# A linear-attention and ternary-FFN kernel: a new order of setup, and value tiles taken out of PSUM by ScalarE

### Which function is being tuned?

```python
xn = layernorm(x)                                   # x: 4 x 2048 x 512
q, k, v = split(xn @ w_qkv.T)                       # 16 heads of 32
fm = lambda z: exp(z @ rf.T / 8 - norm(z))          # 64 random features
kv = fm(k).T @ v                                    # sums over the 2048 rows of a batch
s = (fm(q) @ kv) / (fm(q) @ sum(fm(k)) + 1e-6)
s = s @ w_out.T + b_out
tern = lambda W: sign(W) * min(round(abs(W) / (mean(abs(W)) + 1e-6)), 1)
h = layernorm(gelu(xn @ tern(W_fc).T)) * ln_w + ln_b   # width 2048
out = x + s * silu(h @ tern(W_proj).T)
```

### What was edited?

The key weights are loaded first, and each weight part gets its own scale. For the keys the largest value is found in two halves and combined across partitions by a TensorE transpose, a VectorE maximum and a TensorE product with ones, in place of a GpSimd reduction over all four weights at once. For the values, the queries and the output weight ScalarE sums squares into `mq` instead of VectorE taking maxima. The first key tile is started with the first half of the key weights; the parts of the values are made in that tile, and those of the queries and of the output weight in the next. The ternary weights come one tile later than before: ScalarE writes the sign of (weight + threshold), and one VectorE step each, `make_ternary`, finishes them; `make_negative` is gone. The LayerNorm rows are made around the first feed-forward tile. In all sixteen key tiles `v_out` is on ScalarE, and the three products of `project_v` are taken in another order. Blank lines are left out of the diff.

```diff
+            def load_part(c):
+                sp.dma_start(region[c].rearrange("p (k n) -> p k n", k=KD), w_qkv[:, c * D:(c + 1) * D].rearrange(
+                    "(k p) n -> p k n", p=P)).then_inc(ld[c], 16)
+            load_part(1)
...
+            load_part(2)
+            load_part(0)
             sp.dma_start(region[3].rearrange("p (k n) -> p k n", k=KD),
                          w_out.rearrange("(k p) n -> p k n", p=P)).then_inc(ld[3], 16)
...
-            for t in range(TB):
-                load_x(t + 1)
-                if t == 0:
-                    for i, c in enumerate((1, 2, 0, 3)):
-                        sp.wait_ge(v_wlo, i + 1)
-                        sp.dma_start(region[c], w_fc[c * P:(c + 1) * P, :]).then_inc(ld[c], 16)
-                if t == 2:
-                    for c in range(4):
-                        sp.wait_ge(v_tern, c + 1)
-                        sp.dma_start(region[c].rearrange("p (j n) -> p j n", j=4), w_proj[4 * c * P:4 * (c + 1) * P, :]
-                                     .rearrange("(j p) n -> p j n", p=P)).then_inc(ld[c], 16)
-            sp.wait_ge(v_abc, 2)
+            def load_fc(i):
+                c = ORDER[i]
+                sp.wait_ge(v_wlo, i + 2)
+                sp.dma_start(region[c], w_fc[c * P:(c + 1) * P, :]).then_inc(ld[c], 16)
...
+            def load_proj(i):
+                c = ORDER[i]
+                sp.wait_ge(v_tern, i + 1)
+                sp.dma_start(region[c].rearrange("p (j n) -> p j n", j=4), w_proj[4 * c * P:4 * (c + 1) * P, :]
+                             .rearrange("(j p) n -> p j n", p=P)).then_inc(ld[c], 16)
...
+            load_fc(0)
+            load_fc(1)
+            load_x(2)
+            load_fc(2)
+            load_fc(3)
+            load_x(3)
+            load_proj(0)
+            load_proj(1)
+            load_proj(2)
+            load_x(4)
+            load_proj(3)
             for b in range(B):
                 row(b, b == B - 1)
...
             def layer_norm_rows():
-                pe.wait_ge(v_tern, 8)
-                pe.wait_ge(v_ssb, TB)
-                for j in range(NJ):
-                    i = mm(small[0:6, :], lnp[:, j, :], wpj[:, j, :], j == 0, j == NJ - 1)
-                i.then_inc(pe_ab, 1)
-                for h in range(2):
-                    pe.wait_ge(v_ab if h == 0 else v_abc, 1)
-                    mm(small[:, :], pick[:, h, :], ab6, True, True).then_inc(pe_abc, 1)
-                pe.wait_ge(v_abc, 2)
+                pe.wait_ge(ld_pick, 16)
+                pe.wait_ge(v_ab, 1)
+                for h, o in enumerate((small, tbank)):
+                    mm(o[:, :], pick[:, h, :], ab6, True, True).then_inc(pe_abc, 1)
...
+            def gather_max(p, columns):
+                pe.wait_ge(v_max, p + 1)
+                for i, c in enumerate(columns):
+                    ins = nc.tensor.transpose(small[0:1, (1 + i) * P:(2 + i) * P], mq[:, c:c + 1], ident32[:, :])
+                ins.then_inc(pe_gm, 1)
+            def spread_max(p, c0, c1):
+                pe.wait_ge(v_gm, p + 1)
+                mm(small[:, 96 + c0:96 + c1], ones32[0:1, :], gmx[0:1, c0:c1], True, True).then_inc(pe_gb, 1)
...
-            def project_v(u, off, s):
+            def project_v(u, off, s, low=None):
                 pe.wait_ge(p_free, u + 4 + s + 1)
                 o = proj[s % 2][:, :]
-                for i, (wa, xa) in enumerate(((0, 0), (1, 0), (0, 1))):
+                for i, (wa, xa) in enumerate(((0, 0), (0, 1), (1, 0))):
+                    if low is not None and wa:
+                        pe.wait_ge(v_wlo, low)
                     for k in range(KD):
                         ins = mm(o, xT[:, ds(off + (xa * KD + k) * TOK + s * P, P)], wqkv[:, wa, k, 2 * D:3 * D],
                                  i == 0 and k == 0, i == 2 and k == KD - 1)
...
+            def setup_tile(t):
+                u, f, off = 8 * t, 8 * t, t * XS
+                pe.wait_ge(t_ev, 4 * t + 4)
+                if t == 0:
+                    pe.wait_ge(a_whi, 1)
+                    project_T(u, off, D, (0,), low=1)
+                    gather_max(1, (2, 3))
+                    project_T(u, off, D, (1,))
+                    spread_max(1, W_V, W_RF + 1)
+                    pe.wait_ge(a_whi, 2)
+                    project_T(u, off, D, (2,), low=2)
+                    project_T(u, off, D, (3,))
+                    pe.wait_ge(a_whi, 3)
+                else:
+                    project_T(u, off, D, (0,))
+                    kv_sums(t - 1, u - 8, SUB - 1)
+                    project_T(u, off, D, (1,))
+                    if t == 2:
+                        weight_mean(0)
+                    project_T(u, off, D, (2, 3))
+                if t == 3:
+                    weight_mean(1)
+                project_v(u, off, 0, 3 if t == 0 else None)
+                if t == 3:
+                    pe.wait_ge(v_wlo, 5)
+                    pe.wait_ge(a_set, 2)
+                project_v(u, off, 1)
+                square_sums(4 * t, t)
+                project_v(u, off, 2)
...
+            def high_weights(c, k, half=None):
+                w = wqkv[:, 0, :, c * D:(c + 1) * D] if c < 3 else wo[:, 0, :, :]
+                raw = region[c].rearrange("p (k n) -> p k n", k=KD)
+                r = slice(0, D) if half is None else slice(half * (D // 2), (half + 1) * (D // 2))
+                A(w[:, :, r], raw[:, :, r], ACT.Copy, scale=col(k)).then_inc(a_whi, 1)
...
+            def square_sum(c, i):
+                act.wait_ge(ld[c], 16)
+                A(ternary[1][:, c * RG:(c + 1) * RG], region[c], ACT.Square,
+                  accum_out=mq[:, i:i + 1]).then_inc(a_power, 1)
...
+            def sign(q, i):
+                c = ORDER[i]
+                act.wait_ge(v_thr, q + 1)
+                act.wait_ge(a_gpart, NJ * (q + 1))
+                A(ternary[q][:, c * RG:(c + 1) * RG], region[c], ACT.Sign, bias=thr[:, q:q + 1]).then_inc(a_sign, 1)
             act.wait_ge(v_scale, 1)
-            for c in (1, 2, 0, 3):
-                w, k = (wqkv[:, 0, :, c * D:(c + 1) * D], S_W) if c < 3 else (wo[:, 0, :, :], S_O)
-                A(w, region[c].rearrange("p (k n) -> p k n", k=KD), ACT.Copy, scale=col(k)).then_inc(a_whi, 1)
+            high_weights(1, S_WK, 0)
+            square_sum(2, 2)
...
+            def v_out(n, u, s):
+                act.wait_ge(p_full, u + 4 + s + 1)
+                act.wait_ge(pe_kv, 4 * n + s + 1)
+                act.wait_ge(p_free, u + 4 + s + 2)
+                A(vv[:, s, :, 0:DH], proj[s % 2][:, :].rearrange("p (h c) -> p h c", h=HEADS), ACT.Copy,
+                  scale=QK_DOWN).then_inc(p_free, 1)
...
                     tanh_step(4 * n - 3)
                 if late:
                     tanh_step(16 * b - 3 + t)
-                if setup in (0, 2):
-                    weight_sums(setup // 2, 1)
-                    weight_sums(setup // 2, 2)
+                v_out(n, u, 1)
...
+            def setup_tile(t):
+                u, f = 8 * t, 8 * t
+                for g in range(KD):
+                    split_high(u, 4 * t, g, f)
+                    if t == 0 and g == 1:
+                        act.wait_ge(v_scale, 2)
+                        high_weights(2, S_WV)
+                    if t == 0 and g == 3:
+                        features_high()
+                    if t == 2 and g > 1:
+                        sign(0, g - 2)
+                    if t == 1 and g == 1:
+                        act.wait_ge(v_scale, 3)
+                        high_weights(0, S_WQ)
+                    if t == 1 and g == 3:
+                        high_weights(3, S_O)
+                    if t == 3 and g == 1:
+                        weight_sums(1, 0)
+                    if t == 3 and g == 3:
+                        weight_sums(1, 3)
+                    if g == 2:
+                        normalise(t + 1, 0)
+                if t == 3:
+                    sign(1, 0)
+                    v_out(t, u, 0)
+                for s in range(1, SUB):
+                    normalise(t + 1, s)
+                if t < 3:
+                    v_out(t, u, 0)
+                if t == 0:
+                    constants()
+                if t == 2:
+                    sign(0, 2)
+                v_out(t, u, 1)
+                if t == 0:
+                    square_sum(0, 4)
+                if t == 1:
+                    weight_sums(0, 2)
+                if t == 2:
+                    sign(0, 3)
+                if t == 3:
+                    sign(1, 1)
+                v_out(t, u, 2)
+                if t == 0:
+                    square_sum(3, 5)
+                def q_high(s):
+                    if t == 3:
+                        split_high(PI[0], 16, s, dst=qk0)
+                for s in range(SUB):
+                    if s > 1:
+                        q_high(s)
+                    for h in range(2):
+                        exp_k(t, f, s, h)
+                    if s == 0:
```

(230 more changed lines are left out.)

239 lines of the change are left out of this document (127 added, 112 removed).

### What did one profiled run look like?

The page is one execution under the profiler, slowest core; times in us unless marked ns, Lnnn a source line. Parts: engine busy times, 40 slices in busy tenths (PEclk is TensorE's granted clock), DMA queues, the critical chain, the costliest instruction groups (busy, mean ns, idle before and its releaser), DMA issues.

```text
span 2065.5 us, 39953 instructions
## 1 busy us (share of the span) xinstructions
PE 1962.8 (95%) x13720; PEld 922.3 (45%) x13752; DVE 1582.1 (77%) x2857; ACT 983.8 (48%) x1678; POOL 435.8 (21%) x427
## 2 busy tenths in 40 slices
PE   3888999999999999999999999999999999999997
PEld 1454344444455433444445543444445553344443
DVE  6888775688887677578897777568888878656889
ACT  3453434565543344455553344355554434345654
POOL 2333000022244200012244310002214430000222
PEclk9999999999999999999999999999999999999999
DMA  4130000011111000001111000001111100000012
GB/s 180 63 124 1 1 1 11 0 61 41 41 42 52 1 1 1 11 21 51 41 41 58 26 1 1 11 1 40 47 41 57 27 26 1 1 11 11 31 41 72
DMA packets 33403, 66.57 MB, mean 32 GB/s; under 512 B 3190, under 2 KB 3324, under 8 KB 32764
## 3 DMA queue, kind: packets, MB, share of 16 engines
q1 hardware_dynamic: 33276, 64.89, 9.3%
HBM read 48.10 MB, written 16.78 MB: 31 GB/s over the span
## 4 chain that ended last, share of the span: by engine, by line
PE 83%; DVE 9%; issue 5%; ACT 2%; POOL 0%; DVEq 0%; ACTq 0%; POOLq 0%
PE bank L384 82%; ACT arena L750 1%; DVE arena L1264 1%; PE bank L410 1%; DVE arena L1258 1%; DVE xT L1156 1%; DVE rt_t L1245 0%; DVE rt_y L1250 0%; DVE rt_t L1247 0%; DVE wqkv L1096 0%; DVE xat L1457 0%; ACT xat L750 0%; DVE arena L1217 0%; DVE nk L1648 0%; ACT wpj L750 0%
## 5 line engine op out<-in xcount | busy, mean ns | idle before, releaser
L384 PE MATMUL bank<-wpj,arena 128*128 (+1 forms) x2016 | 479.6, 379 | 4.5 <-ACT xat L750 1.1
L384 PE MATMUL bank<-xT,wfc 128*128 (+1 forms) x2048 | 481.8, 379 | 0.0
L750 ACT ACTIVATE arena<-bank 128x512 f32<-128x512 f32 (+1 forms) x536 | 307.9, 595 | 313.4 <-PE bank L384 291.4
L384 PE MATMUL bank<-xT,wqkv 128*128 128x512 f16 (+1 forms) x1536 | 355.6, 385 | 17.2 <-DVE xT L1156 6.8
L750 ACT ACTIVATE arena<-arena,wn 128x512 f16<-128x512 f32 x256 | 184.8, 722 | 288.0 <-PE bank L384 285.0
L1411 DVE SCALAR_TENSOR_TENSOR arena<-arena,wn 128x512 f16<-128x512 f32 x255 | 208.2, 816 | 137.2 <-ACT arena L750 132.0
L384 PEld LDWEIGHTS bank<-wpj,arena 128*128 128x128 f16 x2048 | 195.9, 98 | 253.6 <-ACT xat L750 18.2
L384 PEld LDWEIGHTS bank<-xT,wfc 128*128 (+1 forms) x2048 | 199.1, 98 | 241.2 <-issue 3.2
L384 PEld LDWEIGHTS bank<-xT,wqkv 128*128 128x128 f16 x1536 | 145.6, 99 | 211.6 <-issue 39.5
L1420 DVE TENSOR_TENSOR arena<-arena 128x512 f32<-128x512 f32 x239 | 212.3, 888 | 0.0
L384 PE MATMUL bank<-wqkv,xT 128*128 128x512 f16 x768 | 175.9, 383 | 4.0 <-DVE arena L1258 4.0
(11 more groups left out here) (179 smaller groups left out, 2223.0 us busy)
## 6 DMA issues: line engine op xcount, KB each, us to landing
S<-in_L_attn_x SPq DMA_DIRECT2D x17, 1024.0 KB, 5.3
out<-xat SPq DMA_DIRECT2D x64, 256.0 KB, 2.1
kvb<-in_L_attn_x SPq DMA_DIRECT2D x62, 256.0 KB, 2.7
S<-in_L_attn_w_qkv SPq DMA_DIRECT2D x3, 1024.0 KB, 7.5
S<-in_L_ffn_W_fc SPq DMA_DIRECT2D x3, 1024.0 KB, 4.8
S<-in_L_ffn_W_proj SPq DMA_DIRECT2D x3, 1024.0 KB, 8.0
xat<-in_L_attn_w_out SPq DMA_DIRECT2D x1, 1024.0 KB, 11.9
xat<-in_L_ffn_W_fc SPq DMA_DIRECT2D x1, 1024.0 KB, 4.9
```

What stands on the lines that cost most here:

```text
L384: return nc.tensor.matmul(o, lhsT, rhs, start=start, stop=stop, skip_group_check=True, **kw)
L750: return nc.scalar.activation(o, i, f, **kw)
```

### How long did it take before?

| | before |
|---|---|
| median of the runs | 2067.55 us |
| the profiled execution, its own time | 2067.3 us |
| span of its trace | 2065.5 us |
| PE busy | 1962.8 us (95%) |
| DVE busy | 1582.1 us (77%) |
| ACT busy | 983.8 us (48%) |
| POOL busy | 435.8 us (21%) |
| chain that ended last | PE 83%, DVE 9%, issue 5%, ACT 2% |

### What did the forecast say?

TensorE was taken to bound the kernel wherever it is fed, which it is not in the setup. The gains 18.5 + 3 + 4 + 2.4 + 2, nearly 30 us, gave 2038 us, range 2024 to 2056.

### Faster or slower?

The kernel now needs 1.0% less time.

The changed kernel took 2045.45 us (median; 2043.9 to 2048.37) against 2067.41 us for the kernel before beside it: ratio 0.9895, 95% interval 0.9878 to 0.9912, 22.0 us less. The profiled execution took 2043.9 us, its span 2042.1 us against 2065.5 us, so the two traces differ by 23.4 us.

What follows compares the result with a forecast made beforehand.

Steps and rivals of the forecast that it cites:

- The start: Setup up to the first key product: key weights first, one maximum before the scale, first product at 20.2 us, 18.5 us gained.
- The first tile: First key tile: value products stand behind fewer low weight parts; with new waits for value scales, 3 us gained.
- The other setup tiles: Tiles 1 and 3: VectorE loses negative halves and value copies, ScalarE's added work delays TensorE; net gain 4 us.
- The LayerNorm rows: LayerNorm rows, costing about 2.4 us of waits (0.8 each, three), come off the path.
- The later key tiles: Twelve later key tiles: of TensorE's 8.2 us wait for VectorE's key features, four fewer VectorE copies save 2 us.
- The feared case: Twelve later value copies' tiles each hold TensorE 2.8 us behind normalisation and tanh: 34 us lost, about 2072 us; slower 0.05.

### Why was the prediction right, and where its sum was off?

**The main cause.** The forecast was about 2038 us, nearly 30 us faster, mostly because the first key product would come earlier. Measured were 2045.45 us, 22.0 us faster, and the main cause is the one that was named: the first key product starts at 21.41 us instead of 38.82 us, 17.4 of the 23.4 us between the two traces. That a delay at this point reaches the end was shown by putting one in: with fourteen more half maxima ahead of the key scale in the changed kernel the first product came 15.74 us later and the kernel took 15.1 us more (16.7 us by the span of the trace).

**The start (18.5 us forecast, 17.4 us measured).** The size was right, and so were its stations: the key scale was forecast near 14.5 us, the last split of x near 19 us and the first product at 20.2 us, and they came at 14.42, 18.81 and 21.41 us. The reason given for the late start of the kernel before was incomplete. The forecast counted reductions on VectorE, four of 2.24 us against two halves, and the high parts behind the scales. It passed over GpSimd. The timeline of the kernel before, the last maximum, the reduction over partitions and the fourth split:

```profile
21.36 0.16 DVE L1185 TENSOR_REDUCE mx<-mq 128x1 f32<-128x3 f32 x1
...
23.05 0.39 POOL L1033 PARTITION_ALL_REDUCE gm<-mx  x1 [5.67 <-issue]
...
30.56 0.61 POOL L995 TENSOR_SCALAR xhl<-S 128x512 f16<-128x512 f32 x1 [7.12 <-issue]
```

The reduction showed 0.39 us of work, but GpSimd stood idle for 5.67 us ahead of it and 7.12 us behind it. Of the 5.67 us, 4.1 us were a wait for the maxima, which were complete at 21.52 us; for the other 1.5 us and for the 7.12 us the trace shows no wait. The fourth block of x was split only at 30.56 us; its transpose, and on VectorE the low key part behind that, waited for it. With only that reduction moved behind the fourth split, the kernel before took 2062.68 us instead of 2067.44 us and its first product came at 33.95 us; the reduction then stood 5.5 us after the last maximum. The Trainium skill (GPSIMD Engine Reference, Instruction dispatch) says that the first call of freshly loaded code pays about 6 us that no instruction shows. The 5.5 us are of that size; the 1.5 us are less, idle time behind the instruction is not in that section, and no run here shows whether code was loaded.

The change has no such instruction, and its key scale is there at 14.42 us where the last of the scales came at 24.6 us. The 12.5 us of the start that remain beside the kernel with the reduction moved can be read from the two traces: the maxima are complete 9.4 us earlier (12.0 against 21.44 us), the way from the last maximum to the scales is 4.7 us shorter (2.6 against 7.3 us), and the way from there to the first product is 1.6 us longer, since the product now waits for the last copy of the transposed x. No run took these three apart.

**The first tile (3 us forecast, 4.0 us measured).** The step said that the value products would stand behind fewer low weight parts. That wait was there in the kernel before, for VectorE's value copies behind the low parts:

```profile
61.51 4.96 PE L384 MATMUL bank<-wqkv,xT 128*128 128x512 f16 x12 [3.95 <-DVE arena L1258]
```

With the value copies put back on VectorE and the low parts left in their new order, it fell to 1.75 us, and 3.95 us stood in the second tile, to which the low parts of the queries and of the output weight had gone. But the first tile then took 40.22 us, no less than the 39.32 us of before; its next twelve value products took 4.43 us, at a granted clock of 0.62 of full speed, instead of 2.75 us. So the new order of the low parts did not shorten this tile by itself; with the copies on ScalarE as well it takes 35.29 us. The size of the step fits by luck: most of it comes from the copies, which the forecast did not count here.

**The other setup tiles (4 us gained forecast, 5.9 us lost measured).** This step failed. It said that in the second and the fourth tile (tiles 1 and 3 in its count from 0) VectorE loses the negative halves and the value copies, that ScalarE's added work costs some of it, and that 4 us are gained net. These two tiles gave 0.7 us together, 3.9 us gained and 3.2 us lost, and the third tile, for which it had no term, lost 6.5 us. It priced what two tiles lose and not what the third gets. The ternary steps of W_fc come one tile later than before, and their remaining half is the dear one: 2.34 us for one step, against 1.28 us for a negative half that went away. Two of them stand ahead of the third tile's square sums. The timeline of the changed kernel there:

```profile
110.85 5.86 DVE L1392 SCALAR_TENSOR_TENSOR wfc<-S,thr,wfc 128x2048 bf16<-128x2048 f32 x2
111.92 2.66 POOL L1198 TENSOR_SCALAR xhl<-S 128x512 f16<-128x512 f32 x1
...
114.66 3.06 POOL L1200 TENSOR_TENSOR xhl<-S,xhl 128x512 f16<-128x512 f32 x1
...
116.63 0.21 DVE L1481 TENSOR_SCALAR ssb<-bank 128x64 f32<-128x64 f32 x1
...
123.85 1.26 PE L406 MATMUL bank<-rfb,arena 64*128 64x128 f16 x24 [4.05 <-DVE arena L1511]
```

TensorE had the square sums done at 112.9 us; VectorE takes them up at 116.63 us, needs 5.8 us for the roots and their scale (4.1 us without the two steps), and the second block of features waits 4.05 us. From 124 to 128 us TensorE's granted clock is then 0.57 of full speed, and the 24 feature products take 1.26 us instead of 0.84 us. So the third tile went from 32.35 to 38.89 us; with these two steps cut to four columns it took 34.37 us and the kernel 2039.58 us, 5.9 us less. Of the 2.0 us that are left, 1.45 us are a wait of TensorE for features behind the third ternary step; that was read and not tried. The second tile, from which the ternary steps had gone, gained 3.9 us; the fourth lost 3.2 us. In the fourth ScalarE takes absolute sums between the key groups, and TensorE waits 3.9 us for their total ahead of the value products; this was read from the trace and not tried.

**The LayerNorm rows (2.4 us forecast, 3.2 us by the traces).** They stood in TensorE's way for 9.15 us between the fourth tile and the first query tile. Up to the first store of the output 6.0 us of this are given back, of which 3.62 and 1.98 us are the same products in their new place in the first feed-forward tile. Only the waits were saved, as forecast.

**The later key tiles (2 us forecast; 6.8 us in these tiles, 4.6 us up to the end, by the traces).** The forecast took 2 us from a wait of 8.2 us for VectorE's key features. Behind 212 us that wait fell to 6.5 us, as forecast, and TensorE's wait ahead of its transposes of x, until VectorE has copied an earlier one out of PSUM, fell from 3.2 to 1.7 us, which the forecast did not count. The key tiles of the three later batches take 127.1, 127.2 and 127.3 us before and 125.0 us each after. With the copies put back on VectorE they took 127.8, 127.0 and 127.1 us, so it is the copies on ScalarE that gain here. The feared case, ScalarE holding up its value copies behind normalisation and tanh, did not come: behind 212 us TensorE's waits for ScalarE's tiles are 1.7 us in both traces.

Not all of the 6.8 us reaches the end. Early in the query tiles of each of these batches TensorE waits 2.31 us in both kernels, and the twelve products behind the wait then run at either level of the clock. Two of the three places in the changed kernel:

```profile
692.48 0.40 PE L535 MATMUL bank<-ident,nrm 128*128 128x128 f16 x4 [2.31 <-DVE nrm L1536]
692.71 2.75 PE L406 MATMUL bank<-xT,wqkv 128*128 128x512 f16 x12
...
1185.48 0.49 PE L535 MATMUL bank<-ident,nrm 128*128 128x128 f16 x4 [2.31 <-DVE nrm L1536]
1185.77 4.39 PE L406 MATMUL bank<-xT,wqkv 128*128 128x512 f16 x12
```

The granted clock was 1.00 of full speed at the first and 0.64 at the second. The low level came once in three in the kernel before and twice in three in the changed one, so 1.65 us were lost there, and why the clock was low at one place and not at the other stays open. Another 0.5 us is lost elsewhere.

With the copies put back on VectorE in all key tiles the kernel took 2054.0 us, 8.55 us more. Its trace is 11.8 us longer than that of the changed kernel, 8.4 us of it ahead of the first store. The move of the copies is thus the second cause of the gain, in the setup and in the later tiles.

The sum by the traces: 17.4 + 4.0 - 5.9 + 3.2 + 4.6 = 23.3 us, against 23.4 us between the spans. The parts are differences between successive points of the same two traces, so that they add up is no proof of their causes.

### What carries over to other kernels?

A launch whose first product waits for a global maximum is worth reading from that product backwards: the releaser that the chain ends in may be an engine whose own work is small, as here 0.39 us of GpSimd with 12.8 us of idle time around it, 4.1 us of them a wait for VectorE. At the head of this chain, which is bound by TensorE, 15.7 us put in cost 15.1 us; what is saved there can be lost again where the work that was moved lands in front of something that TensorE waits for. When a step is moved to a later stage, price it in the stage that receives it, with the order of the receiving engine's queue and not its share of busy time.

### What did the runs show of the hardware?

- The reduction over partitions on GpSimd: 0.39 us long, with 5.67 us idle ahead of it, 4.1 us of them until its input was there, and 7.12 us behind it; put behind the last split it had 7.68 us idle ahead of it, of which the last 5.5 us came after its input was there.
- VectorE and GpSimd can hold each other up. GpSimd's subtraction of 128x512 took 1.15 us alone and 3.06 us beside VectorE's ternary steps; its copy 0.62 us alone and 2.66 us. The two ternary steps beside them took 3.24 and 2.69 us, and 2.34 us is what a step takes alone. But a step that began just ahead of a subtraction kept its 2.34 us, and only the subtraction grew:

```profile
126.92 2.34 DVE L1392 SCALAR_TENSOR_TENSOR wfc<-S,thr,wfc 128x2048 bf16<-128x2048 f32 x1
127.01 3.28 POOL L1200 TENSOR_TENSOR xhl<-S,xhl 128x512 f16<-128x512 f32 x1
```

The Trainium skill (SBUF — State Buffer, Who interferes with whom) says that a VectorE instruction with two SBUF inputs contends with a GpSimd instruction that reads SBUF; these rows agree. A step of the roots over 128x64, which has one such input and which that sentence does not cover, took 0.90 us beside the subtraction where 0.20 us is usual.
- After waits of 3.76 and 4.05 us TensorE's granted clock showed 0.50 of full speed (1.2 GHz) from 84 to 88.8 us and 0.57 from 124 to 128 us, and 24 feature products took 1.47 and 1.26 us instead of 0.84 us. After a wait of 2.31 us, the same each time, twelve products took 2.75 us at full clock in three of six places of the two traces and 4.4 us in the other three, at 0.62 to 0.64. Here a wait cost more than its own length in some places and not in others.
